# Loading the rows of each token block by a count of stored tiles, with a buffer per block

## What was changed

Every block gets its own buffer for the rows of both choices: two in the old place, two in space of the router that is free by then. The router computes for each block the number of tiles that must be stored before its rows are all there: the largest, over the experts, of the expert's first tile plus its tiles up to the end of that block. GpSimd counts stored tiles in `tiles_out`: ahead of put j it waits until put j - 2 has landed, then adds one. SyncE waits for that count, block by block, and issues the loads. The first block is now loaded whole, not in halves, and all four output stores are issued after the loads.

```diff
+        early = arena[:, sums_from:sums_from + TILES * D].rearrange("p (k c x) -> p k c x", k=2, c=TOP_K)
+        late_rows = rx.rearrange("p (k c) b d -> p k c (b d)", k=2)
+        ys = [late_rows[:, 0], late_rows[:, 1], early[:, 0], early[:, 1]]
...
-                for k in range(STORES):
-                    sp.wait_ge(eo_stored[k], 16 * uses_of(k, STORES) * (phase + 1))
+                sp.wait_ge(weights_ready, 1)
+                sp.wait_ge(blocks_counted, phase + 1)
                 for n in range(NB):
-                    if n >= 2:
-                        sp.wait_ge(block_added, NB * phase + n - 1)
-                        if phase:
-                            store_block(n - 2)
...
+                    needed = sp.value_load(tiles_needed[0:1, n:n + 1], min_val=1, max_val=SLOT_TILES)
+                    sp.wait_ge(tiles_out, needed + OUT_LAG + phase * (SLOT_TILES + OUT_LAG))
                     for c in range(TOP_K):
                         r0 = 1 + c * TOK + n * B * P
-                        sp.dma_start(ys[:, n % 2, c].rearrange("p (b d) -> p b d", d=D),
+                        sp.dma_start(ys[n][:, c].rearrange("p (b d) -> p b d", d=D),
...
-            for n in range(NB - 2, NB):
+            for n in range(NB):
                 sp.wait_ge(block_added, NB + n + 1)
                 store_block(n)
...
+                by_block = upto.rearrange("p (n b) e -> p n b e", b=B)[:, :, B - 1, :]
+                link(dve.tensor_scalar(block_tiles[:, :, :], by_block, P / 2 - 0.5, 1.0 / P, ALU.add, ALU.mult))
+                link(dve.tensor_scalar(block_tiles[:, :, :], block_tiles[:, :, :], ROUND, ROUND, ALU.add, ALU.subtract))
+                link(dve.tensor_tensor(block_tiles[:, :, :], block_tiles[:, :, :], over(first, 1, NB), ALU.add))
+                link(dve.tensor_reduce(tiles_needed_f[:, :], block_tiles[:, :, :], AX.X, ALU.max))
+                dve.tensor_copy(tiles_needed[:, :], tiles_needed_f[:, :]).then_inc(blocks_counted, 1)
...
+                dve.wait_ge(tiles_out, SLOT_TILES + OUT_LAG)
                 lane_sums(0)
...
+                def landed(j):
+                    pool.wait_ge(eo_stored[j % STORES], 16 * (phase * uses_of(j, STORES) + j // STORES + 1))
                 def put(j):
+                    if j >= OUT_LAG:
+                        landed(j - OUT_LAG)
+                    pool.sem_inc(tiles_out, 1)
                     pool.wait_ge(eo_ready, phase * SLOT_TILES + j + 1 + EO_CREDIT)
...
+                for j in range(SLOT_TILES - OUT_LAG, SLOT_TILES):
+                    landed(j)
+                pool.sem_inc(tiles_out, OUT_LAG)
```

More of the change, by code:

```diff
@@ L93 @@
 SPARE = 8
+OUT_LAG = 2
 ROWS_CREDIT = R
@@ L220, in macaron_kernel @@
         eo = ffn.take(STORES * D).rearrange("p (k t) -> p k t", k=STORES)
+        sums_from = ffn.at
         onehot_space = ffn.take(OH_BUFS * OH * P)
@@ L225, in macaron_kernel @@
         rx = ffn.take(TILES * D).rearrange("p (n b d) -> p n b d", n=NB, d=D)
-        ys = rx.rearrange("p (k c) b d -> p k c (b d)", k=2)
+        early = arena[:, sums_from:sums_from + TILES * D].rearrange("p (k c x) -> p k c x", k=2, c=TOP_K)
+        late_rows = rx.rearrange("p (k c) b d -> p k c (b d)", k=2)
+        ys = [late_rows[:, 0], late_rows[:, 1], early[:, 0], early[:, 1]]
         rxT_space = ffn.take(2 * B * P)
@@ L297, in macaron_kernel @@
         rv = sb("rv", [P, B])
+        block_tiles = sb("block_tiles", [P, NB, E])
+        tiles_needed_f = sb("tiles_needed_f", [P, NB])
+        tiles_needed = ctx.enter_context(nc.sbuf_tensor("tiles_needed", [P, NB], I32))
         epsv = sb("epsv", [P, 8])
@@ L355, in macaron_kernel @@
             sem(n) for n in ("late_sums", "late_std", "late_ready", "xn_loaded"))
-        y_in = [sem(f"y_in{k}") for k in range(2)]
-        y_half_in, xn_half_ready = sem("y_half_in"), sem("xn_half_ready")
+        y_in = [sem(f"y_in{k}") for k in range(NB)]
+        xn_half_ready, blocks_counted, tiles_out = sem("xn_half_ready"), sem("blocks_counted"), sem("tiles_out")
         dest_ready, dest_of_ready = sem("dest_ready"), sem("dest_of_ready")
@@ L406, in experts @@
                                  rx[:, n]).then_inc(xn_stored, 16)
-                for k in range(STORES):
-                    sp.wait_ge(eo_stored[k], 16 * uses_of(k, STORES) * (phase + 1))
+                sp.wait_ge(weights_ready, 1)
+                sp.wait_ge(blocks_counted, phase + 1)
                 for n in range(NB):
-                    if n >= 2:
-                        sp.wait_ge(block_added, NB * phase + n - 1)
-                        if phase:
-                            store_block(n - 2)
[L416 to L424, removed]
+                    needed = sp.value_load(tiles_needed[0:1, n:n + 1], min_val=1, max_val=SLOT_TILES)
+                    sp.wait_ge(tiles_out, needed + OUT_LAG + phase * (SLOT_TILES + OUT_LAG))
                     for c in range(TOP_K):
                         r0 = 1 + c * TOK + n * B * P
-                        sp.dma_start(ys[:, n % 2, c].rearrange("p (b d) -> p b d", d=D),
+                        sp.dma_start(ys[n][:, c].rearrange("p (b d) -> p b d", d=D),
                                      y_dram[r0:r0 + B * P, :].rearrange("(t b) d -> t b d", b=B)).then_inc(
-                                         y_in[n % 2], 16)
+                                         y_in[n], 16)
             def store_block(n):
@@ L1146, in first_block @@
             def first_block():
-                xb, yb = X[:, 0:B, :], ys[:, 0].rearrange("p c (b d) -> p c b d", d=D)
-                for half, landed in enumerate((y_half_in, y_in[0])):
+                xb, yb = X[:, 0:B, :], ys[0].rearrange("p c (b d) -> p c b d", d=D)
+                dve.wait_ge(y_in[0], 16 * TOP_K)
+                for half in range(2):
                     bs = slice(4 * half, 4 * half + 4)
-                    dve.wait_ge(landed, 16 * TOP_K)
                     for c in range(TOP_K):
@@ L1330, in combine @@
             def combine(phase, n):
-                dve.wait_ge(y_in[n % 2], 16 * TOP_K * (phase * NB // 2 + n // 2 + 1))
+                dve.wait_ge(y_in[n], 16 * TOP_K * (phase + 1))
                 xb = X[:, n * B:(n + 1) * B, :]
                 for c in range(TOP_K):
-                    link(dve.tensor_tensor(xb, xb, ys[:, n % 2, c].rearrange("p (b d) -> p b d", d=D), ALU.add))
+                    link(dve.tensor_tensor(xb, xb, ys[n][:, c].rearrange("p (b d) -> p b d", d=D), ALU.add))
                 dve.sem_inc(block_added, 1)
```

## The computation

```python
def body(out, inputs):
    e, gw, uw, dw = inputs
    sel = topk_i == e
    mask = sel.any(axis=-1)
    w_tok = (topk_p * sel).sum(axis=-1)
    cnt = mask.sum().astype(xf.dtype)
    mean_w = jnp.where(cnt > 0, w_tok.sum() / jnp.maximum(cnt, 1.0), 0.0)
    h = jax.nn.silu(xf @ gw.T) * (xf @ uw.T)
    eo = h @ dw.T
    out = out + mask[:, None].astype(xf.dtype) * eo * mean_w
    return (out, None)
...
x = L0_attn_hidden
x = x + 0.5 * _L0_ffn_ref(_layernorm(x, axis=-1), ...)
x = x + _L0_attn_ref(_layernorm(x, axis=-1), ...)
x = x + 0.5 * _L0_ffn_ref(_layernorm(x, axis=-1), ...)
return x
```

## Baseline

| what | value |
|---|---|
| median of 3 runs | 1143.37 us (1141.78 to 1144.66) |
| the profiled execution | 1140.73 us, span 1138.7 us |
| PE, DVE, ACT, POOL busy | 72%, 73%, 41%, 60% of the span |
| loads from y_dram | 14 issues, 512.0 KB each by the page's column, 5.4 us median to landing |
| put | 142, median 2.3 us to landing |
| tile loops | about 85 to 280 us and 918 to 1113 us, one tile every 2.79 us; the last put starts at 1112.49 |

### Its profile

The page is one execution under the profiler, slowest core; times in us unless marked ns, Lnnn a source line. Parts: engine busy times, 40 slices in busy tenths (PEclk is TensorE's granted clock), DMA queues, the critical chain, the costliest instruction groups (busy, mean ns, idle before and its releaser), DMA issues.

```text
span 1138.7 us, 19208 instructions
## 1 busy us (share of the span) xinstructions
PE 818.5 (72%) x5196; PEld 677.5 (60%) x5197; DVE 834.0 (73%) x1976; ACT 466.1 (41%) x834; POOL 684.2 (60%) x787
## 2 busy tenths in 40 slices
PE   5479999997685983379638963603165699999990
PEld 4469999997344443234434433402144699999990
DVE  6766565564759999899989999898656755565653
ACT  4354444443356453624652465101132644444430
POOL 1136777763029873698859885989500167777740
PEclk9989999999795976589566966555565799999995
DMA  9101111111400000000000000000042011111116
GB/s 376 68 20 47 48 46 49 46 46 41 136 0 38 19 0 1 1 19 0 1 0 1 1 1 1 0 0 0 1 194 102 8 48 49 46 47 48 46 35 226
DMA packets 16502, 52.81 MB, mean 46 GB/s; under 512 B 5496, under 2 KB 5888, under 8 KB 15680
## 3 DMA queue, kind: packets, MB, share of 16 engines
q1 hardware_dynamic: 7360, 33.57, 7.8%
q0 software_dynamic: 9088, 18.63, 5.4%
HBM read 35.53 MB, written 16.65 MB: 46 GB/s over the span
## 4 chain that ended last, share of the span: by engine, by line
PE 46%; DVE 36%; POOL 6%; ACT 4%; issue 4%; DMA 2%; DVEq 0%; SPq 0%; POOLq 0%; ACTq 0%; PEldq 0%
PE gate_up_ps L554 23%; PE xt_eo_ps L564 11%; DVE gate_up_ps L1546 5%; DVE arena L1540 4%; DVE arena L1527 3%; DVE arena L1501 3%; DVE xt_eo_ps L1537 3%; PE turn L494 2%; DVE arena L1530 2%; PE turn L512 2%; PE turn L615 2%; DMA arena<-y_dram 2%; POOL arena L1723 2%; PE xt_eo_ps L541 1%; PE turn L486 1%
## 5 line engine op out<-in xcount | busy, mean ns | idle before, releaser
L554 PE MATMUL gate_up_ps<-arena 128*128 128x128 f32 x2272 | 280.1, 277 | 0.0
L554 PEld LDWEIGHTS gate_up_ps<-arena 128*128 128x128 f32 x2272 | 268.1, 194 | 0.0
L1672 POOL DMA_INDIRECT arena<-xn_dram,token_of x142 | 140.3, 988 | 171.7 <-DVE token_of L1263 127.4
L1681 POOL DMA_INDIRECT y_dram<-arena,dest_of x142 | 143.8, 1012 | 87.1 <-issue 53.9
L824 ACT ACTIVATE arena<-gate_up_ps 128x512 f32<-128x512 f32 x142 | 84.8, 597 | 167.6 <-PE gate_up_ps L554 167.6
L564 PE MATMUL xt_eo_ps<-arena 128*128 x1136 | 150.3, 276 | 1.3 <-DVE arena L1300 1.3
L564 PEld LDWEIGHTS xt_eo_ps<-arena 128*128 128x128 f32 x1136 | 138.3, 192 | 1.7 <-issue 1.7
L1291 DVE TENSOR_TENSOR arena<-arena,gate_up_ps 128x512 f32<-128x512 f32 x142 | 97.6, 687 | 52.5 <-ACT arena L824 32.5
L1307 DVE COPY arena<-arena 128x512 f32 x142 | 61.4, 433 | 79.9 <-issue 79.0
L1810 POOL TENSOR_TENSOR arena<-states,arena 128x512 f32<-128x512 f32 x64 | 81.0, 1266 | 54.8 <-DVE arena L1501 36.4
L830 ACT ACTIVATE arena<-arena 128x512 f32 x142 | 89.6, 631 | 58.1 <-PE gate_up_ps L554 56.8
(11 more groups left out here) (248 smaller groups left out, 1543.4 us busy)
## 6 DMA issues: line engine op xcount, KB each, us to landing
arena<-y_dram SPq DMA_DIRECT2D x14, 512.0 KB, 5.4
xn_dram<-arena SPq DMA_DIRECT2D x10, 512.0 KB, 9.8
arena<-gate_wt SPq DMA_DIRECT2D x2, 2048.0 KB, 10.1
arena<-up_wt SPq DMA_DIRECT2D x2, 2048.0 KB, 14.6
arena<-down_wt SPq DMA_DIRECT2D x2, 2048.0 KB, 19.3
arena<-xn_dram,token_of POOLq DMA_INDIRECT x142, 2.6
y_dram<-arena,dest_of POOLq DMA_INDIRECT x142, 2.3
X<-hidden SPq DMA_DIRECT2D x4, 512.0 KB, 6.1
```

The costliest lines, as they stand in the source:

```text
L554: last = pe.matmul(ps[:, k % 2, c * P:(c + 1) * P], weights[:, k % 2, c * P:(c + 1) * P], xsT[:, k % 2, :], start=True, stop=True)
L1672: pool.indirect_dma_start(out=rows[:, k, :], out_offset=None, in_=xn_dram, in_offset=bass.IndirectOffsetOnAxis(ap=token_of[:, j:j + 1], ax ...
L1681: pool.indirect_dma_start(out=y_dram, out_offset=bass.IndirectOffsetOnAxis(ap=dest_of[:, j:j + 1], axis=0), in_=eo[:, j % STORES, :], in_o ...
```

## A guess before measuring

The prediction took the y rows' return to hold VectorE after both tile loops, whose tiles are TensorE-bound. It summed 1143.4 - 13 (end) - 7.5 (middle), plus a little of the costs, to 1123.3 us, range 1118 to 1129.5.

## On the chip

The kernel now needs 1.8% less time.

The changed kernel took 1122.53 us (median of 4 runs, 1120.91 to 1126.22) against 1143.05 us (4 runs, 1141.78 to 1144.66): ratio 0.9824, 95% interval 0.9800 to 0.9848. Its profiled execution took 1123.41 us with a span of 1121.6 us, 17.1 us less than the span before.

What follows compares the result with a forecast made beforehand.

Steps and rivals of the forecast that it cites:

- The middle, forecast 7.5 us: After the first tile loop: the first block's add moves 7.5 us forward, and TensorE's next work with it.
- the first add leads the path: Middle: VectorE's later 12.4 us wait for ScalarE belongs to a chain that starts from the first block.
- the later waits for rows: Middle: waits of the adds after the first are worth nothing, since VectorE waits 12.4 us for ScalarE afterwards.
- The end, forecast 13 us: Kernel's end: loads start during the tile loop, so the span ends near 1125.5, 13 us saved.
- 10.4 forecast: Kernel's end: four adds of about 2.6 us follow VectorE's last product at 1111.73, to 1122.1.
- The next step: Kernel's end: the last store takes 3.1 us from the add's end, so the span ends near 1125.5.
- The costs: Five small VectorE operations per router, some 1 us, mostly hidden; a wait and an increment per tile on GpSimd.
- The feared stretching of the tile loop: Slower case, chance 0.03: GpSimd instructions and load traffic stretch the 2.79 us tile by 0.18 over 142 tiles, 25 us.
- one premise: GpSimd in the tile loop: put j-2 has landed after 2.3 us, long before 5.6, when its wait comes.
- the forecast of 20: Whole kernel: 20 us saved, from 13 at the end and 7.5 in the middle, with a little of the costs left.

## Looking back

### Why the prediction was right

The prediction was 1123.3 us, in a range of 1118 to 1129.5; the kernel took 1122.53 us, against 1143.05 before.

**Main cause.** The rows are loaded while the tile loop still runs, so the transfer and its start leave the path at both places. With everything kept but the loads held until all 71 tiles are stored, the kernel took 1136.06 us, 13.5 us more than the changed kernel (11.7 us by the ratios of the two to the kernel before timed beside each, 0.9926 and 0.9824). In that trace VectorE again waited 8.07 us for rows in the middle and 8.34 us at the end, and the stretches behind the two loops took 8.2 and 6.9 us longer; the changed kernel waits for none.

**The four buffers** are the smaller part. With the early loads and the two old buffers it took 1127.48 us, 5 us more than with four (2.4 us by the ratios, 0.9845 and 0.9824, whose intervals overlap; 3.5 us at the end of the traces, which carry this reading), since block 2 waits 5.16 us for its rows. With late loads, four buffers shorten the end from 27.0 to 22.9 us. By medians they bring more there (1136.06 against 1144.62 us) than these 4.1 us; the rest is not explained by any wait, and clock differences of that size occur between executions of one kernel.

**The middle, forecast 7.5 us.** Right. The stretch from the first loop's last product to the attention's third add shrank from 454.95 to 447.12 us, 7.8 us. That the first add leads the path, and the later waits for rows don't, was right too: VectorE's later wait for ScalarE grew from 12.4 to 14.8 us, and with early loads and the two old buffers, where blocks 2 and 3 waited 2.25 and 0.86 us for their rows again, the stretch took 447.82 us all the same.

**The end, forecast 13 us.** The adds came as forecast: the last one ended 10.3 us after the last product (10.4 forecast); the loads of block 3 were issued at 1105.08 us, 0.5 us ahead of the end of that product. The next step failed: "the last store took 3.1 us from the add's end", and then the span would end. It ended 5.7 us after the last add. GpSimd's closing drain, which had been in the shadow of the loads, ended the kernel, at 1121.38 us, while the store had landed by 1118.80. Two things put it there: GpSimd waits for scatter j - 2 ahead of scatter j, and those landings stretched beside the new loads from a median of 2.3 us to 4.2 in the last 42 us; and it waits for its last scatter to land, until 1114.14 us, ahead of a drain of 7.2 us. The first of the two decides. Where no load ran beside the last scatters, the drain ended 10.3 us after the last product (all loads held until 71 tiles were stored) and 10.5 us after it (two buffers); in the changed kernel it ended 15.8 us after that product, and the last store had landed after 13.2. With the last two scatters left out, which write to spare rows, the span ended 3.1 us after the last add. The end thus gave 11.0 us in the profiles instead of 13, and that kernel had 2.4 us more of it.

The loads and the scatters go through two queues of the same 16 transfer engines. The Trainium skill states in the page DMA: Bandwidth & Descriptors, section Queues, rings and completion order, that each engine serves its queues in turn, a packet at a time. The trace agrees in so far as the landings stretched, to 4.2 us beside loads against 2.3; that the taking of turns is the cause, no run here shows.

**The costs.** Right for VectorE: the new router operations ran in the shadow of the wait for dest_f (4.4 down to 2.5 us), and the first loop's last product came 0.17 us later. The feared stretching of the tile loop did not come: the second loop took 194.50 us from first to last product in every kernel. On GpSimd one premise failed: scatter j - 2 was to have landed after 2.3 us, "long before 5.6". GpSimd waited 17.9 us in all for such landings, and up to 4.0 us for one of them near the end of the second loop. VectorE never waited for a free store buffer, so the loops lost nothing, but these waits moved the drain to the end.

**Not in the sum: the clock.** Of the 7.8 us won in the middle, 6.1 were left at the end of the second loop in the profiles, as a stretch of the attention took 106.1 instead of 104.0 us at a lower granted clock (0.67 against 0.83 in its last 10 us); that the clock is the cause was read from the traces and not tested. The medians show 20.5 us of gain, the profiles 17.1; the forecast of 20 lies nearest the medians, and part of that closeness is luck.

### What to carry to other kernels

A scatter followed by a full reload need not be a barrier: if the order of the tiles is known, count the stored ones and let each consumer wait for its own number. Early loads brought most of this gain even with the old buffers; own buffers came second. When a tail is shortened, look at which other engine's closing work then ends the kernel: here GpSimd's drain cost 2.4 to 2.6 us that no busy time shows.

### What was not expected of the hardware

GpSimd's closing drain lasted 7.0 to 8.4 us in the records of all these kernels, while VectorE's took 0.02 us. The 8.4 us are the kernel before, where the drain's record begins ahead of the last scatter's. Beside loads, a scatter took up to 5.35 us to land, against 2.2 to 3.0 in the kernel before. And the same stretch of attention work took 104.0, 106.1 or 108.3 us, with a granted clock of 0.83, 0.67 or 0.50 in its last 10 us. Its length repeated to 0.3 us in second profiles of two kernels, one of which ran 5 us faster in its three other executions.
